# A spline table in three-plane blocks, and the target search inside the conv sweep

### What does this kernel compute?

```python
# N = 6250 nodes, E = 100000 edges, 5 x 5 x 5 kernel table, S = 8 corners
def spline_conv(x, row, col, basis, idx, W, b):
    N = x.shape[0]
    Fout = W.shape[2]
    z = jnp.einsum('ni,kio->nko', x, W).reshape(N * K, Fout)
    gathered = z[col[:, None] * K + idx]
    msg = jnp.einsum('es,eso->eo', basis, gathered)
    out = jax.ops.segment_sum(msg, row, num_segments=N)
    deg = jax.ops.segment_sum(jnp.ones_like(msg[:, 0]), row, num_segments=N)
    return out / jnp.maximum(deg, 1.0)[:, None] + b
basis, idx = spline_basis(pseudo)
h = jax.nn.elu(spline_conv(jnp.ones((N, 1)), row, col, basis, idx, stn1_w, stn1_b))
h = jax.nn.elu(spline_conv(h, row, col, basis, idx, stn2_w, stn2_b))    # 64 -> 64
h = jax.nn.elu(h @ stn3_w + stn3_b)
t = h @ stn4_w + stn4_b                                                # 3 values a node
new_pseudo = jnp.clip(pseudo + t[col] - t[row], 0.0, 1.0)
basis2, idx2 = spline_basis(new_pseudo)
return spline_conv(x, row, col, basis2, idx2, conv_w, conv_b)           # 32 -> 32
...
x = _layernorm(x + layer_0(x)); then three attention layers, two GCN layers and three
hops of a mean over the incoming edges, each block with a residual and a layernorm
```

### What does the change do?

- The stn2 table is stored as two blocks of three planes each (planes 0 to 2 and 2 to 4, 150 rows a node instead of 125), the plane as the innermost index, in double buffers. An edge then needs one gather of 20 rows, 5120 bytes, instead of two of 7 rows, 1792 bytes.
- The adjacency scatters of the target search move into the stn2 sweep, one behind every second gather, with their addresses and values staged by VectorE; the basis sweep takes the other half of the columns.
- The target search and the conv sweep become one loop in chunks of 14 columns. For the chunk three ahead VectorE makes the one-hot rows, picks and sums t, and computes cell, weights and index, between the steps of the conv sum of the current chunk.
- The conv table's inputs and weights share one tensor, and the setup of the conv weights for all edges at once is gone.

```diff
+    SLOTS = 3
+    K3T = 2 * KD * KD * SLOTS
...
-        z_stn2 = dram("z_stn2", [NP * K3, H1])
+        z_stn2 = dram("z_stn2", [NP * K3T, H1])
@@ summed_sweep
+                                    if scatter and k % 2 == 0 and k // 2 < some[b]:
+                                        if k == 0:
+                                            g.wait_ge(sem(f"pairs_staged{b}"), 1)
+                                            g.sem_inc(sem(f"pairs_staged{b}"), -1)
+                                        g.indirect_dma_start(
+                                            out=adj, out_offset=bass.IndirectOffsetOnAxis(ap=pair_at[b][:, k // 2:k // 2 + 1], axis=0),
+                                            in_=pair_val[b][:, k // 2:k // 2 + 1], in_offset=None).then_inc(sent[b].sem, 16)
...
@@ SplineTable
-                self.blocks = [sb(st, f"block{a}", [P, KD * KD, self.slots, fo]) for a in range(self.n_blocks)]
+                self.blocks = [[sb(st, f"block{a}{e}", [P, KD * KD, SLOTS, fo]) for e in range(2)] for a in range(2)]
...
+            def places(self, plane):
+                return [(a, plane - 2 * a) for a in range(2) if 0 <= plane - 2 * a < SLOTS]
...
+                                a.dma_start(self.zv[:, bass.ds(it * TB + k, 1), first:first + KD * KD * SLOTS, :],
+                                            self.blocks[full][k % 2][:, :, :, :].rearrange("p u s o -> p (u s) o").unsqueeze(1)
+                                            ).then_inc(self.stored[full][k % 2].sem, 16)
@@ stage_spline_sweep
-                shape = [KD + 2, 2, fo] if paired else [2, KD + 2, fo]
-                ring = [sb(st, f"ring{b}", [P, ch] + shape) for b in range(2)]
+                span = KD * SLOTS + SLOTS + 2
+                ring = [sb(st, f"ring{b}", [P, ch, span, fo]) for b in range(2)]
...
@@ stage_targets is gone, stage_conv_sweep is new: VectorE's loop
+                    with v.Fori(0, steps) as it:
+                        for b in range(2):
+                            col = it * (2 * ch) + b * ch
+                            later = it * (2 * ch) + (b + AHEAD) * ch
+                            parity = (b + AHEAD) % 2
+                            v.wait_ge(c[b].sem, it * per + (per + g_base[b]))
...
+                            step(v.tensor_copy(wgt8, w8[:, bass.ds(col, ch), :]))
+                            for n in range(4):
+                                wgt = wgt8[:, :, 2 * n:2 * n + 2].unsqueeze(3).to_broadcast([P, ch, 2, fo])
+                                last = v.tensor_tensor(acc[n] if n < 2 else pair[n], pair[n], wgt, ALU.mult)
+                            step(last)
+                            pick(parity, 0)
+                            pick(parity, 1)
+                            v.tensor_tensor(acc[0], acc[0], pair[2], ALU.add)
+                            step(v.tensor_tensor(pair[3], acc[1], pair[3], ALU.add))
+                            pick(parity, 2)
...
+                            pick(parity, 3)
+                            step(v.tensor_tensor(sums[b][:, :, :].rearrange("p f j -> p j f"), acc[0][:, :, 0, :], pair[3][:, :, 1, :], ALU.add))
+                            v.sem_inc(sem(f"ring_free{b}"), 1)
+                            pick(parity, 4)
+                            make(1 - parity, later + ch)
...
+                            step(v.tensor_tensor_scan(flat, decay[:, :, :].rearrange("p f j -> p (f j)"), flat, 0.0, ALU.mult, ALU.add))
+                            v.sem_inc(sem("sums_ready"), 1)
+                            v.tensor_copy(tail[:, :], sums[b][:, :, ch - 1])
+                            place(later)
@@ its TensorE
+                    def chunk(parity):
+                        pe.wait_ge(sem("hot_made"), 1)
+                        pe.sem_inc(sem("hot_made"), -1)
+                        turn(parity, 0)
+                        for u in range(1, len(units) + 1):
+                            pe.wait_ge(sem("lo_rows_ready"), 1)
+                            pe.sem_inc(sem("lo_rows_ready"), -1)
+                            if u < len(units):
+                                turn(parity, u)
+                            look(parity, u - 1)
@@ program
-                                     lambda g: scatter_pairs(g, at_a, val_a, 0, J // 2))
+                                     lambda g: scatter_pairs(g, at_a, val_a, J // 2, J))
...
-                    stage_targets(tt, dst_s[:, :], pseudo, spread, deg_d, lambda g: scatter_pairs(g, at_a, val_a, J // 2, J))
-                pair_scope.close()
-                spline_setup(pseudo, w8, K3P, cell_i[0:1], dst_s)
-                    stage_spline_sweep(z_conv, FX, cell_i[0:1], w8, keep_s, run_conv, tail, CH)
+                    stage_conv_sweep(z_conv, K3P, tt, spread, pseudo, dst_s[:, :], deg_d, keep_s, run_conv, conv_tail)
```

More of the change, by code:

```diff
@@ L698, in _, with summed_sweep @@
                     v.sem_inc(dve_step, -1)
-        def summed_sweep(gathers, ch, width, produce, dest, keep, tail, decay_in_psum=False, pool=None, pairs=None):
+        def summed_sweep(gathers, ch, width, produce, dest, keep, tail, decay_in_psum=False, pool=None, pairs=None, scatter=None):
             steps = J // ch // 2
@@ L713, in summed_sweep @@
                 per = 16 * ch * len(gathers)
+                if scatter:
+                    at_a, val_a = scatter
+                    some = [ch - ch // 2, ch // 2]
+                    pair_at = [sb(st, f"pair_at{b}", [P, some[b]], I32) for b in range(2)]
+                    pair_val = [sb(st, f"pair_val{b}", [P, some[b]], F16) for b in range(2)]
+                    sent = [counted(f"pairs_sent{b}") for b in range(2)]
+                    sent_base = [k.base for k in sent]
+                    for b in range(2):
+                        sent[b].base += 16 * some[b] * steps
                 @block.gpsimd
@@ L727, in _ @@
                                         ).then_inc(c[b].sem, 16)
+                                    if scatter and k % 2 == 0 and k // 2 < some[b]:
[5 more added lines that the diff above has]
+                                            in_=pair_val[b][:, k // 2:k // 2 + 1], in_offset=None).then_inc(sent[b].sem, 16)
+                    if scatter:
+                        for b in range(2):
+                            g.wait_ge(sent[b].sem, sent_base[b] + 16 * some[b] * steps)
+                            g.wait_ge(sem(f"pairs_staged{b}"), 1)
+                            g.sem_inc(sem(f"pairs_staged{b}"), -1)
                     if pool:
@@ L808, in _, with stage_pairs_of @@
                 def _(v):
+                    def stage_pairs_of(b, col):
+                        v.tensor_scalar(pair_at[b][:, :], at_a[:, bass.ds(col, some[b])], 0, None, ALU.bitwise_or)
+                        v.tensor_copy(pair_val[b][:, :], val_a[:, bass.ds(col, some[b])]).then_inc(dve_step, 1)
+                        v.wait_ge(dve_step, 1)
+                        v.sem_inc(dve_step, -1)
+                        v.sem_inc(sem(f"pairs_staged{b}"), 1)
                     v.memset(tail[:, :], 0.0)
@@ L813, in _ @@
                     v.sem_inc(sem("decay_cleared"), 1)
+                    if scatter:
+                        for b in range(2):
+                            stage_pairs_of(b, b * some[0])
                     for b in range(2):
@@ L843, in _ @@
                             v.sem_inc(dve_step, -1)
+                            if scatter:
+                                v.wait_ge(sent[b].sem, it * (16 * some[b]) + (16 * some[b] + sent_base[b]))
+                                v.sem_inc(dve_step, 1)
+                                v.wait_ge(dve_step, 1)
+                                v.sem_inc(dve_step, -1)
+                                stage_pairs_of(b, it * ch + (ch + b * some[0]))
                     for b in range(2):
@@ L1456, in f @@
                     v.sem_inc(dve_step, -1)
-                    for d, s in enumerate((KD * KD, KD, 1)):
+                    for d, s in enumerate(strides):
                         v.scalar_tensor_tensor(ix[:, :], cell[:, :, d], float(s), ix[:, :], ALU.mult, ALU.add).then_inc(dve_step, 1)
@@ L1476, in __init__ @@
                 self.zv = z.rearrange("(t p u) o -> p t u o", p=self.nodes, u=self.n_blocks * KD * KD)
[L1477 to L1479 removed]
+                both = sb(st, "pair_x_w", [2 * kin, NP])
+                self.flat = both[0:kin, :]
+                self.wsb = both[kin:2 * kin, 0:K3 * fo].rearrange("i (k o) -> i k o", o=fo)
+                self.cell = sb(st, "pair_cell", [2 * kin, self.nodes])[kin:2 * kin, :]
                 self.blocks = [sb(st, f"pair_block{a}", [self.nodes, KD * KD, 2, fo]) for a in range(self.n_blocks)]
@@ L1593, in __init__ @@
                 self.acc = [ps(st, f"planes{n}", [P, banks, 512]) for n in range(2)]
[L1594 to L1598, removed]
+                self.stored = [[counted(f"z_stored{2 * a + e}") for e in range(2)] for a in range(2)]
+                self.per = [TB - TB // 2, TB // 2]
```

(58 more changed lines are left out.)

487 lines of the change are left out of this document (291 added, 196 removed).

### What does the profiler show before the change?

One profiled execution on the slowest core, in us unless ns is written; L12 is line 12 of the kernel. 1 busy time (PEld: TensorE's weight loads), 2 busy tenths in 40 slices (PEclk: granted clock), 3 DMA queues, 4 the chain that ended last, 5 costly groups with the idle time before them and its releaser, 6 DMA issues. The chain is left out here.

```text
span 12824.6 us, 84874 instructions
## 1 busy us (share of the span) xinstructions
PE 3493.7 (27%) x19713; PEld 2186.6 (17%) x19713; DVE 5436.1 (42%) x7001; ACT 2482.3 (19%) x3625; POOL 6756.2 (53%) x6784
## 2 busy tenths in 40 slices
PE   4344201763333333303500010001000100005877
PEld 3222101331111111302500000001000100004544
DVE  5333485444454444303754442222222377773111
ACT  0222152432222222101200001111111134430000
POOL 2666475006666666573057767776777566661000
PEclk8555555985555555556755555555555555557899
DMA  6000021877777777200046641111111123335799
GB/s 272 2 3 3 12 106 63 345 295 230 240 238 231 238 233 233 64 0 0 0 134 188 176 108 36 34 33 27 36 33 33 26 73 93 95 98 186 320 386 360
DMA packets 587391, 1693.59 MB, mean 132 GB/s; under 512 B 268075, under 2 KB 322770, under 8 KB 569201
## 3 DMA queue, kind: packets, MB, share of 16 engines
q0 software_dynamic: 292720, 608.23, 18.6%
q1 hardware_dynamic: 230560, 722.30, 14.5%
q10 hardware_dynamic: 63952, 361.30, 7.6%
HBM read 1016.07 MB, written 675.24 MB: 132 GB/s over the span
## 5 line engine op out<-in xcount | busy, mean ns | idle before, releaser
L1997 POOL DMA_INDIRECT ring<-tab_gat,at x2352 | 2347.4, 998 | 928.3 <-issue 835.5
L724 POOL DMA_INDIRECT ring<-z_stn,at x1568 | 1514.8, 966 | 1506.8 <-POOLq L721 991.1
L724 POOL DMA_INDIRECT ring<-z_conv,at x784 | 794.3, 1013 | 853.9 <-POOLq L721 592.9
L1517 PE MATMUL pair_acc<-pair_w,pair_cell 32*112 32x384 f32 (+1 forms) x1120 | 806.0, 887 | 1499.7 <-issue 468.9
L578 POOL DMA_INDIRECT sorted<-rows,at x784 | 800.8, 1021 | 710.6 <-POOLq L576 477.3
L1100 POOL DMA_INDIRECT adj<-val_a,at_a x784 | 785.5, 1002 | 335.0 <-issue 255.7
L2576 PE MATMUL acc<-spot,ones 128*128 128x128 f32 x6 | 2.3, 487 | 3444.1 <-PEq L1965 2243.5
L1267 PE MATMUL acc<-tile,parts 128*96 128x448 f16 (+1 forms) x3430 | 728.5, 361 | 254.4 <-DVE parts L1191 139.2
L1916 DVE COPY corner_banks<-w 128x56 f32 (+1 forms) x140 | 35.7, 255 | 1549.5 <-issue 389.7
L2108 DVE COPY peak<-peak 128x6 f32<-128x6 f32 x112 | 21.4, 191 | 1567.3 <-DMA ring<-tab_gat,at 1521.1
L1517 PEld LDWEIGHTS pair_acc<-pair_w,pair_cell 32*112 32x112 f32 x1120 | 307.8, 295 | 1996.9 <-issue 1996.9
(11 more groups left out here) (510 smaller groups left out, 9794.9 us busy)
## 6 DMA issues: line engine op xcount, KB each, us to landing
tile<-adj SPq DMA_DIRECT2D x490, 784.0 KB, 21.4
z_stn<-block ACTq DMA_DIRECT2D x245, 800.0 KB, 4.9
z_conv<-pair_block ACTq DMA_DIRECT2D x224, 700.0 KB
run_gat<-out_rows SPq DMA_DIRECT2D x56, 1596.0 KB
adj<-zero SPq DMA_DIRECT2D x49, 1568.0 KB
run_basis<-out_rows SPq DMA_DIRECT2D x28, 1750.0 KB
ring<-tab_gat,at POOLq DMA_INDIRECT x2352
run_gat<-out_rows SPq DMA_DIRECT2D x56, 672.0 KB
```

Source lines behind the costliest of these rows:

```text
L724: g.indirect_dma_start(out=view(bufs[b], k), out_offset=None, in_=table, in_offset=bass.IndirectOffsetOnAxis(ap=at[n][b][:, k:k + 1], axis ...
L1517: last = pe.matmul(self.acc[g][0:self.nodes, n, 0:(hi - lo) * self.fo], self.cell[:, :], cols, start=True, stop=True)
L1997: g.indirect_dma_start(out=ring[b][:, k, :], out_offset=None, in_=tab_gat, in_offset=bass.IndirectOffsetOnAxis(ap=at[b][:, k:k + 1], axis= ...
```

### What were the times without the change?

| what | value |
|---|---|
| time, median of 3 | 11370.15 us (11356.3 to 11380.15) |
| the profiled execution's span | 12824.6 us |
| VectorE, GpSimd, TensorE busy in it | 5436.1, 6756.2, 3493.7 us |
| HBM read, written | 1016.07 MB, 675.24 MB |
| table for stn2, about 2220 to 2790 us | 570 us |
| stn2 sweep, about 2860 to 5140 us | 2280 us |
| target search, about 5383 to 6440 us | 1057 us |
| conv sweep, about 6540 to 7560 us | 1020 us |

### What did the forecast say?

It took GpSimd's gathers and transfers as both near the stn2 sweep's limit, VectorE as the limit behind it. Table +40, stn2 sweep -125, later stages +40, rounded down for vanishing setup: about 70 less, 11300 us, range 10980 to 11600.

### Did it help?

The edit saved 1.5% of the run time.

| kernel | time, us | ratio to before, 95% interval |
|---|---|---|
| before | 11370.15 (11356.3 to 11380.15) | |
| changed | 11201.58 (11183.33 to 11205.95) | 0.9848 [0.9831, 0.9866] |

The change makes the kernel 168.6 us faster; 70 us were forecast. The busy time by stage of the changed kernel, with the same columns as the earlier trace rows: table, stn2 sweep, merged target and conv loop.

A forecast was written before the change was run, and what follows sets the result against it.

The forecast's parts named there:

- The table's term: stn2 table: grows from 125 to 150 rows a node, so its 570 us grow by about 40.
- The stn2 sweep's term: stn2 sweep: half the gathers, 697 MB moved at 380 GB/s is 1835 us, with gaps about 1920: 125 less.
- 392 scatters fit beside the gathers: stn2 sweep: the moved scatters fit in, since 1176 GpSimd instructions take about 1350 us.
- unspecified gaps: stn2 sweep: gaps, not explained, that lengthen 1835 us at 380 GB/s to about 1920.
- the term for target search, setup and conv sweep: Stages behind the stn2 sweep: VectorE limits the merged loop, about 1500 us against 1460 before, 40 us more.
- The 900 us for the conv sweep: Conv sweep of the kernel before: its estimated time without profiling.
- about 0.15 us of this off every GpSimd transfer: First profile: about 0.15 us a GpSimd transfer, and most of the 652 us, belong to profiling.
- setup work that vanishes: Sum of the terms: rounded down for vanishing setup ops, to about 70 us less.
- the stall of TensorE and VectorE in the target search: Target search: most of the 652 us belong to profiling; if part is real, the time falls toward 11000 us.
- VectorE limits the merged loop: Merged loop: 384 us target work, 500 us conv work and some twenty small steps in 56 chunks make about 1500 us.
- The feared wait for TensorE's picks: Merged loop: picks wait for TensorE at low clock, 3 to 5 us a chunk; with useless wide gathers, 11580 us.

### Why the direction was right and the size too small

The main cause of the gain is the wide gather: with the three-plane table alone the kernel took 11161.72 us, 198 us less than before. The old stn2 sweep issued 14 gathers a chunk and was limited by GpSimd, which takes about 1.3 us for an indirect transfer whether a row has 1792 or 5120 bytes: it ran 2057 us, 1.31 us a gather, with the DMA engines 0.83 busy at 265 GB/s. The new one issues 7 and is limited by the bytes: it runs 1793 us at 0.99 and 390 GB/s, and with its gathers cut from 5120 to 2048 bytes, their number and order kept, the sweep of the changed kernel fell from 1929 to 1617 us. It moves 697 MB where the old one moved 543, and is still faster. Computing and storing the larger table takes back 50 us. The second gain is the merge of target search and conv sweep, 85 to 102 us. Moving the scatters into the stn2 sweep loses about 130 us.

- The table's term, 40 us more, was about right: 566 us became 616.
- The stn2 sweep's term, 125 us less to about 1920 us, came out at 128 less, 1929 us, by luck: two errors cancel. The prediction held that 392 scatters fit beside the gathers, since GpSimd had time for them, and ascribed the distance from 1835 to 1920 us to unspecified gaps. Without the scatters the sweep takes 1795 us, so there are no such gaps; 134 us are the scatters. GpSimd has the time (1176 transfers at 1.3 us are 1529 us), but it issues in order: between the gathers of one buffer the scatters stretch the issue from about 7.8 us to 11.5, and to 13.1 where a wait for their staging falls among them, and the DMA engines run short (0.94 busy). Issued behind the gathers, the same 392 scatters leave the sweep at 1765 us and the kernel at 11035.95 us. In this sweep their small packets are not the cost.
- The step that failed is the term for target search, setup and conv sweep. The prediction set 1460 us before (500, 60 and 900) against 1500 for the merged loop, 40 us lost; measured were 1649 against 1549, 100 us gained. The merged loop was mis-sized by 49 us, the stages before it by 189, and that made the miss. The 900 us for the conv sweep are 148 of the 189: a second profile of the same kernel, whose span of 11368.3 us agrees with the timed kernel, shows 1048 us, 1.34 us a gather. Some 56 us of this were lost in reading the first profile, where the row taken for the sweep (1020 us) holds 754 of its 784 gathers and the whole sweep took 1076. Some 90 us come from an assumption: the first profiled execution was 1454 us longer than the timed one, and the prediction took about 0.15 us of this off every GpSimd transfer, 118 us in the conv sweep, where the excess was 28. The other 45 us are the target search, 500 against 545.
- In the stn2 sweep the same deduction came near the truth (2045 against 2057 us): its excess was 265 us, from 2871 to 5193 us in the first profile, or 0.17 us a gather. The target search had 518 us of excess (1063 against 545). Of the rest of the 1456 us, 264 lie before the table and 356 behind the conv sweep. So the excess was not spread evenly over the transfers.
- The sum of the terms as they stand is 45 us less. The prediction made it 70 for setup work that vanishes, but 60 us for bounds and setup already stand in the 1460.
- That the stall of TensorE and VectorE in the target search, 652 us in the first profile, would be absent from a timed execution was right: in the second profile the search takes 545 us, and leaving its scatters out of the old kernel changed nothing (ratio 1.0001 [0.9991, 1.0011]). The prediction put it down to profiling in general, which the second profile doesn't bear out. Why one profiled execution stalled there stays open; no run here reproduced it.
- That VectorE limits the merged loop was right. With the small steps done once for two chunks, the loop fell from 1549 to about 1420 us. The feared wait for TensorE's picks did not come: VectorE waits 0.3 us before a pick.

The Trainium skill's page "DMA: Bandwidth & Descriptors", section "Where 436 GB/s comes from", puts the HBM side of a transfer at about 358 GB/s a core, half of what a memory stack gives two cores. This kernel runs on one core, and the share did not hold it back: the sweep of 5120-byte gathers and stores ran at 390 GB/s, and at 397 with the scatters behind. By the page's figure 697 MB would be 1947 us, an estimate; 1765 were measured. The Trainium skill's section "Specifications" of the same page asks for 512 bytes or more a transfer for line rate. The scatters write 2 bytes each, and by this rule they would slow a full sweep wherever they stand in it. The stn2 sweep doesn't bear that out for 392 x 128 such packets: there it was their place among GpSimd's instructions that cost time. Beside the table the same packets cost 43 us, and no run says whether their size is the reason.

It also stays open why the sweep with the scatters behind its gathers (1765 us) is 30 us shorter than the one without scatters (1795 us).

### What carries over to other kernels?

When one engine issues transfers in order, ask which of them the next buffer waits for, and put all the others, with their waits, behind those: the same 392 two-byte scatters cost a sweep 134 us between its gathers and nothing behind them. If a profiled execution is far from the timed ones, don't spread the excess over its rows; take a second profile, or bound each stage both with and without it, and widen the range by the difference. Check too that the window of a stage holds all of its instructions: 30 missing gathers hid 56 us here. And where small instructions on few columns fill an engine that bounds a loop, do them for several chunks at once: 14 steps on 28 columns, in place of 14 steps twice on 14, gave 116 us.

### What did the runs show of the hardware?

- A gather of 128 rows takes GpSimd 963 to 987 ns at 1792 and at 5120 bytes a row; with 0.3 us between instructions that is a pace of about 1.3 us. Which limit a gather meets follows from the bytes: at 1792 GpSimd's pace, with the DMA engines 0.83 busy, at 5120 the DMA engines (0.99).
- Gathers of 5120 bytes a row with stores beside them reached 397 GB/s, the DMA engines shown as 1.01 busy.
- Two profiles of one kernel differed by 1456 us in span (12824.6 and 11368.3), with timed runs within 0.3%. In the target search of the longer one TensorE, VectorE and ScalarE barely advanced for 652 us, while GpSimd issued 392 scatters.
